# Norm weights applied to activations instead of matrices, and a front that runs by pairs of tiles

### Which function is being tuned?

```python
h = rms(x) * attn_norm_w
q, k, v = h @ Wq, h @ Wk, h @ Wv                       # 64, 64, 128 columns
glog = log_sigmoid(h @ Wgk1 @ Wgk2 + bgk2) / 16        # per channel decay
o = gla_chunk(q * 16**-0.5, k, v, glog)                # 4 heads
o = rms(o, per head) * gnorm_w * silu(h @ Wg)
x2 = o @ Wo + x
n = rms(x2) * mlp_norm_w
x = layernorm(x + x2 + (silu(n @ W_gate) * (n @ W_up)) @ W_down)
hid = gelu(x @ bin(w1).T + b1)                         # bin(w) = mean|w| * sign(w), per row
out = layernorm(x + hid @ bin(w2).T + b2)
```

### Which lines change?

- Wq, Wk, Wv, Wg, Wo, W_gate and W_up are loaded where they are used, and no matrix is scaled. `anw` and `mnw` multiply in the copies of the transposes out of PSUM, `gnw` in the product with the root (`normed`), and the factor 16**-0.5 of the queries goes into the epsilon of the head norm (`eps_o`).
- Mixed columns of W_gate and W_up come by five small DMAs into `w_mix`.
- Chunk 0 is transposed and copied by pairs of tiles, the second pair in bank 3; its first two value tiles stand ahead of `project_g(0)`.
- The values of chunk 1 stand ahead of gates 2 and 3, the queries of chunk 0 ahead of decay 0.
- Copies of `gk1T` and of the decay weights move from VectorE to ScalarE; the preparation of `dsum` and some z steps move back in VectorE's order; half of the zeroing of `att` moves back on ScalarE; fewer `keep_busy`.

```diff
-            keep_busy(3)
-            turn_x(0)
+            keep_busy(1)
             pe.wait_ge(S["gk1T_ok"], 1)
             pe.wait_ge(gk2_w_in, 16)
             pe.matmul(bank(6)[:, 0:DK], gk1T[:, :], gk2_in[:, :], start=True, stop=True).then_inc(S["gkw_ps"], 1)
             keep_busy(1)
+            turn_x0(0)
+            keep_busy(2, half)
+            project_vz(0, 0, 1)
+            turn_x0(1)
+            project_vz(0, 1, TB)
             project_g(0)
             turn_x(1)
-            project_vz(0)
+            project_vz(0, TB, TC)
+            project_g(1)
             turn_x(2)
-            project_g(1)
+            project_vz(1)
             turn_x(3)
             project_g(2)
             project_g(3)
-            project_vz(1)
             project_vz(2)
             project_vz(3)
+            project_qk(0)
             decay(0)
-            project_qk(0)
             decay(1)
...
+            def copy_xT0(a):
+                act.wait_ge(S["xT_pe"], a + 1)
+                act.activation(xT[:, 0, halves(a)], xT_ps(0, a * TB)[:, halves(a)], ACT.Copy, scale=anw[:, 0:1])\
+                    .then_inc(S["xT_ok"], 1)
...
-            scale_x()
+            act.wait_ge(S["gk1T_ps"], 1)
+            act.activation(gk1T[:, :], bank(6)[0:R, 0:P], ACT.Copy).then_inc(S["gk1T_ok"], 1)
+            act.wait_ge(S["gkw_ps"], 1)
+            act.activation(w_vz[:, DV:VZ], bank(6)[:, 0:DK], ACT.Copy).then_inc(S["w_z_ok"], 1)
             act.wait_ge(anw_in, 16)
-            act.wait_ge(vg_w_in, 32)
-            act.activation(w_g[:, :], w_in[:, 2 * DK + DV:2 * DK + 2 * DV], ACT.Copy, scale=anw[:, 0:1])\
-                .then_inc(S["w_g_ok"], 1)
-            copy_xT(0)
-            act.activation(w_vz[:, 0:DV], w_in[:, 2 * DK:2 * DK + DV], ACT.Copy, scale=anw[:, 0:1])\
-                .then_inc(S["w_v_ok"], 1)
+            copy_xT0(0)
+            copy_xT0(1)
+            copy_xT(1)
             silu_g(0)
-            copy_xT(1)
+            silu_g(1)
             copy_xT(2)
-            silu_g(1)
             copy_xT(3)
...
+            squares_x(0, 0, TB)
+            squares_x(0, TB, TC)
+            squares_x(1, 0, TB)
+            scale_x(0, 0, TB)
...
+            z_start(0)
+            z_negative(0)
             dve.wait_ge(S["up_to_ok"], 1)
             dve.tensor_scalar(dsum[0:half, 1:P + 1], dsum[0:half, 1:P + 1], -1.0 / GATE_NORMALIZER, None, ALU.add)
...
-            prepare_o()
             mask(0, 0)
             mask(0, 1)
             make_state(0)
+            z_end(3)
             scale_qk(2)
-            prepare_mlp()
```

More of the change, by code:

```diff
@@ L62, in bank, with xT_ps @@
             return banks[:, i, :]
-        def xT_ps(c):
-            return bank(c % 2)
+        def xT_ps(c, t=0):
+            return bank(3 if c == 0 and t >= TB else c % 2)
         def g_ps(c):
@@ L112, in gla_block_and_binary_ffn @@
         eps = sb("eps", [P, 1])
+        eps_o = sb("eps_o", [P, 1])
         busy = sb("busy", [P, P])
         minus_half = sb("minus_half", [P, TC])
-        w_in = sb("w_in", [P, 2 * DK + 2 * DV])
         anw = sb("anw", [P, 1])
@@ L120, in gla_block_and_binary_ffn @@
         z_bias = sb("z_bias", [P, DK])
-        wo_in = sb("wo_in", [P, D])
         gnw = sb("gnw", [P, 1])
@@ L134, in gla_block_and_binary_ffn @@
         w_o = sb("w_o", [P, D])
-        w_gu = sb("w_gu", [P, 2 * IB])
-        w_mix = sb("w_mix", [P, 2 * P])
-        w_ups = sb("w_ups", [P, half])
+        w_mix = sb("w_mix", [P, 2, P])
         w_down = sb("w_down", [P, NI + 1, D])
@@ L195, in gla_block_and_binary_ffn @@
         x_in = [sem(f"x_in{b}") for b in range(NB)]
-        anw_in, attn_w_in, vg_w_in, gk1_w_in, gk2_w_in = sem("anw_in"), sem("attn_w_in"), sem("vg_w_in"), sem("gk1_w_in"), sem("gk2_w_in")
+        anw_in, qk_w_in, gk1_w_in, gk2_w_in = sem("anw_in"), sem("qk_w_in"), sem("gk1_w_in"), sem("gk2_w_in")
+        g_w_in, v_w_in = sem("g_w_in"), sem("v_w_in")
         z_bias_in, wo_w_in, mlp_w_in = sem("z_bias_in"), sem("wo_w_in"), sem("mlp_w_in")
         down_w_in, ffn_w_in, out_done = sem("down_w_in"), sem("ffn_w_in"), sem("out_done")
-        w12_in = sem("w12_in")
+        w12_in, gnw_in, mnw_in = sem("w12_in"), sem("gnw_in"), sem("mnw_in")
         k_in = [sem(f"k_in{c}") for c in range(NC)]
@@ L203, in gla_block_and_binary_ffn @@
         for name in ("eps_ok", "ident_ok", "consts_zero", "up_to_ok", "same_zero", "dsum_ok",
-                     "causal_ok", "att_zero", "keT_zero", "gk1T_ps", "gk1T_ok", "gkw_ps", "w_qk_ok", "w_v_ok", "w_z_ok",
-                     "w_g_ok", "warm_ok", "w_o_ok", "w_gu_ok", "half_ok", "sign1_ok",
+                     "causal_ok", "att_zero", "keT_zero", "gk1T_ps", "gk1T_ok", "gkw_ps", "w_z_ok",
+                     "warm_ok", "half_ok", "sign1_ok",
                      "sign2_ok", "abs1_ok", "alpha1_ok", "abs2_ok", "alpha2_ok", "bin2_ok", "sign1T_ps", "sign1T_ok", "bin2T_ps", "bin2T_ok"):
             S[name] = sem(name)
-        for name in ("xve_ok", "xrs_ok", "xh_dve", "xh_act", "xT_pe", "xT_ok", "g_pe", "gs_ok", "vz_pe",
+        for name in ("xve_ok", "xrs_ok", "xh_dve", "xT_pe", "xT_ok", "g_pe", "gs_ok", "vz_pe",
                      "v_ok", "v_act", "zb_ok", "zna_ok", "ze_ok", "zl_ok", "glog_ok", "dec_pe", "dec_ok", "qk_pe", "qk_ok", "k_ok",
@@ L268, in _ @@
             sp.dma_start(z_bias[:, :], bgk2.partition_broadcast(P)).then_inc(z_bias_in, 16)
-            sp.dma_start(w_in[:, 0:DK], Wq).then_inc(attn_w_in, 16)
-            sp.dma_start(w_in[:, DK:2 * DK], Wk).then_inc(attn_w_in, 16)
+            sp.dma_start(w_qk[:, :, 0, :], Wq.rearrange("p (h d) -> p h d", d=HD)).then_inc(qk_w_in, 16)
+            sp.dma_start(w_qk[:, :, 1, :], Wk.rearrange("p (h d) -> p h d", d=HD)).then_inc(qk_w_in, 16)
             sp.dma_start(w1_in[:, :, :], w1.rearrange("(p j) d -> p j d", p=P)).then_inc(w12_in, 16)
             sp.dma_start(w2_in[:, :], w2).then_inc(w12_in, 16)
-            sp.dma_start(wo_in[:, :], Wo).then_inc(wo_w_in, 16)
+            sp.dma_start(w_o[:, :], Wo).then_inc(wo_w_in, 16)
             for h in range(H):
-                sp.dma_start(gnw[h * E:(h + 1) * E, :], gnorm_w.rearrange("(e a) -> e a", a=1)).then_inc(wo_w_in, 16)
+                sp.dma_start(gnw[h * E:(h + 1) * E, :], gnorm_w.rearrange("(e a) -> e a", a=1)).then_inc(gnw_in, 16)
             sp.dma_start(b1_col[:, :], b1.rearrange("(p j) -> p j", p=P)).then_inc(ffn_w_in, 16)
@@ L279, in _ @@
             sp.dma_start(gu_in[:, I:2 * I], W_up).then_inc(mlp_w_in, 16)
-            sp.dma_start(mnw[:, :], mlp_norm_w.rearrange("(p a) -> p a", a=1)).then_inc(mlp_w_in, 16)
+            sp.dma_start(mnw[:, :], mlp_norm_w.rearrange("(p a) -> p a", a=1)).then_inc(mnw_in, 16)
+            g_rest, u_rest = W_gate[:, IB:I], W_up[:, IB:IB + HP]
+            sp.dma_start(w_mix[:, 0, 0:half], g_rest[:, HP:IR]).then_inc(mlp_w_in, 16)
+            sp.dma_start(w_mix[:, 0, half:IR], g_rest[:, 0:HP]).then_inc(mlp_w_in, 16)
+            sp.dma_start(w_mix[:, 0, IR:P], u_rest).then_inc(mlp_w_in, 16)
+            sp.dma_start(w_mix[:, 1, 0:HP], u_rest).then_inc(mlp_w_in, 16)
+            sp.dma_start(w_mix[:, 1, HP:P], g_rest).then_inc(mlp_w_in, 16)
             for j in range(2):
@@ L322, in _ @@
                     .then_inc(S["xrs_ok"], 1)
-            pool.wait_ge(S["w_qk_ok"], 1)
+            pool.wait_ge(S["zna_ok"], 1)
             pool.memset(w_down[:, 2:4, :], 0.0).then_inc(S["down_zero"], 1)
@@ L394, in turn_x, with turn_x0 @@
             def turn_x(c):
-                pe.wait_ge(S["xh_dve"], c + (1 if c == 0 else 2))
+                pe.wait_ge(S["xh_dve"], c + 2)
                 if c >= 2:
-                    pe.wait_ge(S["xT_ok"], c - 1)
+                    pe.wait_ge(S["xT_ok"], c)
                 for t in range(TC):
[L399 to L402, removed]
                     ins = pe.transpose(xT_ps(c)[:, cols(t)], xh[:, c * TC + t, :], ident[:, :])
+                ins.then_inc(S["xT_pe"], 1)
+            def turn_x0(a):
+                pe.wait_ge(S["xh_dve"], a + 1)
+                for t in range(a * TB, (a + 1) * TB):
+                    ins = pe.transpose(xT_ps(0, t)[:, cols(t)], xh[:, t, :], ident[:, :])
                 ins.then_inc(S["xT_pe"], 1)
@@ L407, in project_g @@
                 if c == 0:
-                    pe.wait_ge(S["w_g_ok"], 1)
-                pe.wait_ge(S["xT_ok"], c + 1)
+                    pe.wait_ge(g_w_in, 16)
+                pe.wait_ge(S["xT_ok"], c + 2)
                 if c >= 2:
@@ L412, in project_g, with project_vz @@
                 pe.matmul(g_ps(c), w_g[:, :], xT[:, c, :], start=True, stop=True).then_inc(S["g_pe"], 1)
-            def project_vz(c):
+            def project_vz(c, a=0, z=TC):
                 if c == 0:
-                    pe.wait_ge(S["w_v_ok"], 1)
+                    pe.wait_ge(v_w_in, 16)
                     pe.wait_ge(S["w_z_ok"], 1)
-                pe.wait_ge(S["xT_ok"], c + 1)
+                    pe.wait_ge(S["xT_ok"], 1 + a // TB)
```

(100 more changed lines are left out.)

### What did one profiled run look like?

The page is one execution under the profiler, slowest core; times in us unless marked ns, Lnnn a source line. Parts: engine busy times, 40 slices in busy tenths (PEclk is TensorE's granted clock), DMA queues, the critical chain, the costliest instruction groups (busy, mean ns, idle before and its releaser), DMA issues.

```text
span 108.4 us, 2360 instructions
## 1 busy us (share of the span) xinstructions
PE 102.9 (95%) x807; PEld 79.0 (73%) x807; DVE 78.9 (73%) x277; ACT 64.5 (60%) x126; POOL 43.2 (40%) x79
## 2 busy tenths in 40 slices
PE   5999999999999999999999999999999999999940
PEld 5966589676868787855486667467689999999930
DVE  2989919999587787649856964796888575656891
ACT  4754688873375797879652361427486657555350
POOL 6666040005050517401999455046046553030570
PEclk9999999999999999999999999999999999999999
DMA  2965440002202000000000000000000000303015
GB/s 56 279 178 182 119 113 19 0 2 46 45 10 45 7 6 0 0 6 0 0 3 0 0 3 6 0 0 0 0 0 0 0 0 6 97 0 97 0 35 161
DMA packets 7659, 4.12 MB, mean 38 GB/s; under 512 B 1888, under 2 KB 7200, under 8 KB 7648
## 3 DMA queue, kind: packets, MB, share of 16 engines
q1 hardware_dynamic: 6896, 3.77, 12.7%
q10 hardware_dynamic: 752, 0.21, 0.8%
HBM read 2.54 MB, written 1.05 MB: 33 GB/s over the span
## 4 chain that ended last, share of the span: by engine, by line
PE 93%; DVE 3%; issue 1%; POOLq 1%; POOL 0%; DVEq 0%
PE banks L608 10%; PE banks L647 10%; PE banks L573 10%; PE banks L581 6%; PE banks L423 5%; PE banks L671 5%; PE banks L480 4%; PE banks L503 4%; PE banks L439 4%; PE banks L412 4%; PE banks L633 3%; PE banks L635 3%; PE banks L531 3%; PE banks L451 3%; PE banks L521 3%; PE banks L403 2%
## 5 line engine op out<-in xcount | busy, mean ns | idle before, releaser
L903 ACT ACTIVATE hid<-banks,b_col,alpha 128x512 f32<-128x512 f32 x16 | 12.2, 776 | 7.6 <-PE banks L635 7.6
L332 POOL TENSOR_SCALAR_AFFINE_SELECT att<-att 128x256 f32<-128x256 f32 x16 | 6.1, 408 | 21.7 <-ACT att L823 21.7
L647 PEld LDWEIGHTS banks<-bin2T,hid 128*128 128x128 f32 x96 | 12.4, 191 | 0.9
L647 PE MATMUL banks<-bin2T,hid 128*128 128x128 f32 x96 | 12.6, 275 | 0.0
L608 PEld LDWEIGHTS banks<-w_down,act_T 128*128 128x128 f32 x64 | 8.2, 191 | 4.1 <-issue 4.0
L384 POOL TENSOR_TENSOR ln_rs<-ln_ve,minus_half 128x1 f32<-128x1 f32 (+1 forms) x7 | 5.3, 754 | 11.9 <-DVE ln_ve L1273 11.8
L868 ACT ACTIVATE gate_s<-banks 128x512 f32<-128x512 f32 x8 | 4.7, 596 | 8.2 <-PE banks L573 8.2
L380 POOL TENSOR_TENSOR k_up<-qk,b_row 128x128 f32<-128x128 f32 x16 | 7.0, 467 | 5.4 <-DVE qk L1245 5.4
L608 PE MATMUL banks<-w_down,act_T 128*128 128x128 f32 x64 | 8.6, 278 | 0.0
L573 PE MATMUL banks<-nT,w_gu 128*128 128x512 f32 x16 | 8.2, 593 | 0.0
L581 PE MATMUL banks<-nT,w_gu 128*128 128x512 f32 x16 | 8.2, 592 | 0.0
(11 more groups left out here) (157 smaller groups left out, 257.0 us busy)
## 6 DMA issues: line engine op xcount, KB each, us to landing
xs<-_attn_hidden_states_dram SPq DMA_DIRECT2D x8, 128.0 KB, 3.1
out_dram<-xh SPq DMA_DIRECT2D x3, 256.0 KB, 2.3
w_in<-in_L_ffn_w_dram SPq DMA_DIRECT2D x2, 256.0 KB, 3.2
k_up<-qk SPq DMA_DIRECT2D x12, 32.0 KB, 2.0
out_dram<-xh SPq DMA_DIRECT2D x3, 64.0 KB, 2.2
gu_in<-in_L_attn_W_gate_dram SPq DMA_DIRECT2D x1, 176.0 KB, 3.3
gu_in<-in_L_attn_W_up_dram SPq DMA_DIRECT2D x1, 176.0 KB, 3.3
w_down<-in_L_attn_W_down_dram SPq DMA_DIRECT2D x2, 64.0 KB, 2.9
```

The lines of the kernel that those rows point to most:

```text
L332: ins = pool.affine_select(out=part, in_=part, compare_op=ALU.is_ge, fill=0.0, base=0, pattern=[[0, TB], [1, P]], channel_multiplier=-1)
L647: ins = pe.matmul(ffn_ps(c, t), hid[:, n % 4, cols(t)], bin2T[:, j, :], start=(j == 0 and t == 0), stop=(j == NF - 1), skip_group_check=True)
L903: act.activation(hid[:, n % 4, :], hid_ps[n % 3], ACT.Gelu, bias=b1_col[:, j:j + 1], scale=alpha1[:, j:j + 1]).then_inc(S["hid_ok"], 1)
```

### How fast was the old version?

| | us |
|---|---|
| median of 3 runs (range) | 110.43 (110.22 to 110.5) |
| profiled execution, own time | 110.14 |
| its span in the trace | 108.4 |
| PE busy | 102.9 (95%) |
| DVE busy | 78.9 (73%) |
| ACT busy | 64.5 (60%) |
| POOL busy | 43.2 (40%) |

### What happened to the run time?

New time over old: 1.0094, so slower.

The changed kernel takes 111.47 us (median of 4, 111.27 to 113.13) beside 110.33 us for the kernel before on the same chip; the ratio is 1.0094, 95% interval 1.0072 to 1.0116. It is slower by about 1.1 us. In some executions of the kernels whose front goes by pairs, matmuls in part of the first 14 us take up to twice their usual time and the whole is 1 to 2.6 us longer; the 113.13 us is taken for one of them and is left out of the ratio.

What follows compares the result with a forecast made beforehand. TensorE, 95% busy, bounds the kernel. About 0.7 us won at the start is given back at the decays: decay 1 0.45 us late, less 0.1 to 0.15 us from VectorE, giving 110.8 us, range 110.1 to 111.5.

Steps and rivals of the forecast that it cites:

- Scalings are worth next to nothing: VectorE and ScalarE: taking scalings off them gains next to nothing by itself, as TensorE is 95% busy.
- Direction and place of the loss: Decays: decay 0 near 18.8 us instead of 18.38, decay 1 near 20.65, 0.45 late; slower by over 0.3%: chance 0.42.
- The gates' end: Last gate projections on TensorE: end near 14.95 us instead of 14.34, chunk 1's values now being ahead of gates 2 and 3.
- 6.51 + 1.4 + 0.25: TensorE from 6.7 us to the gates' end: old work 6.51 us, chunk 1's values 1.4, second pair's transposes 0.25.
- the 0.7 us that the early value tiles win: Front: first value tile near 6.7 us, two tiles done by 7.9, so about 0.7 us won there.
- From the gates' end to decay 1: Chain over SiLU, table load, softplus: 3.76 us from gates' end to log gates; then 1.83 us from decay to decay.
- The queries leave the gap ahead of decay 1 unfilled: Between the decays: with queries ahead of decay 0, nothing fills the wait for its exponential; 1.83 us from decay to decay.
- Give-back of 0.1 to 0.15 us by the lighter VectorE: First masks, after the decays: the lighter VectorE gives 0.1 to 0.15 us back; later stages stay dense and unchanged.

### Why was the prediction right in direction and short in size?

The main cause of the 1.1 us: with the values of chunk 1 ahead of the last two gates and the first queries ahead of the first decay, TensorE runs out of work while the chain gate, SiLU, table load, softplus, decay 0, exponential is still running. It waits 0.20 us ahead of decay 0 and 0.78 us ahead of decay 1, and decay 1 starts at 21.36 us instead of 20.21. The order alone, put into the kernel before with everything else untouched, took 111.48 us against 110.18 for that kernel and showed the same two waits; TensorE's old order throughout, with the unscaled matrices kept, took 110.07 us.

- **Scalings are worth next to nothing.** Held. VectorE had 2.9 us less work in the changed kernel (0.9 us of it because the preparation of `dsum` ran shorter at its new place); with TensorE's old order kept, all this made the kernel 0.2% faster (0.9979, interval 0.9965 to 0.9993).
- **Direction and place of the loss.** Held: late gates, late decays, 110.8 us forecast with a range of 110.1 to 111.5, and 111.47 measured, at the range's upper edge. The forecast loss of about 0.4 us is a third of the measured 1.1; that the time still lies inside is owed to the width of the range and not to the sum.
- **The gates' end: the mis-sized term.** Between the first value tile and the end of the gates the prediction allowed "about 0.1 us of waits". The tile started at 6.81 us (forecast near 6.7), the gates ended at 15.61 (forecast near 14.95). The prediction's terms without waits (6.51 + 1.4 + 0.25) make 8.16 us and the trace took 8.80, so some 0.64 us went into waits. They are for ScalarE's copies: by pairs, there is too little between a transpose and the projection that needs its copy. Gate 0 stands idle 0.33 us for the second pair's copy; gate 1 starts at 10.56, with the two value tiles ahead of it begun at 9.62 and worth 0.65 us, so some 0.29 us late; its copy runs 9.82 to 10.51. Most of the 0.7 us that the early value tiles win is thus given back within the front. The kernel before, with nothing but the order of values and queries changed, ended its gates at 15.64 us.
- **What the new front costs where the decays do not hide it.** With values and queries put back and matmuls on zeros in the front's waits, the shorter executions took 110.58 to 110.65 us, 0.4 us more than the kernel before. A trace of that kernel has gate 2 waiting 0.39 us for the copy of chunk 2, whose transposes the change put behind gate 1. Whether that or the pairs make the 0.4 us stays open.
- **From the gates' end to decay 1.** Forecast 3.85 us to decay 0 and 1.83 to decay 1; measured 3.82 and 1.93. This link was read rightly from the rows of before.
- **The queries leave the gap ahead of decay 1 unfilled.** True, but filling it alone wins nothing: with the queries alone put back behind decay 0 the two waits became one of 1.06 us ahead of decay 0, the way from the gates' end to decay 1 took 5.76 us against 5.75, and no execution was under 111.57 us.
- **What the prediction missed: either move is enough.** It took the values' place as the cause. With the values alone put back, decay 0 stood behind values and queries at 19.78 us without a wait, decay 1 followed at 21.61, and the time was 111.56 us, against 111.47 for the changed kernel. Decay 1 is held by the later of two things, the gates' chain or TensorE's own queue ahead of decay 0; the change made both late by about the same, so that undoing one shows nothing.
- **Give-back of 0.1 to 0.15 us by the lighter VectorE.** Missed: decay 1 is 1.15 us late and the first MLP gate 1.19. The trace of the changed kernel lists no wait of TensorE behind decay 1 that a lighter VectorE could shorten.

### What carries over to other kernels?

Where two engines hand a long chain to and fro, put its links first in the queue of the engine that is full, and the work that nobody waits for behind them: early work is only worth what it lets the next long chain start earlier. When one move shows no effect on being undone, undo it together with its neighbour before calling it harmless: two bounds of equal height hide each other. And splitting a stage in halves pays only if there is other work between each half and the copy it waits for: here gate 0 waited 0.33 us for the second half's copy.

### What did the runs show of the hardware?

**A scale read from a tile makes ScalarE's copy longer.** Copies of one transposed chunk out of PSUM took 0.60 us with no scale; with the norm weight as scale they take 0.69. ScalarE's timelines of the kernel before and of the changed kernel, one row of each:

```profile
9.55 0.60 ACT L786 ACTIVATE xT<-banks 128x512 f32<-128x512 f32 x1
...
9.82 0.69 ACT L803 ACTIVATE xT<-banks,anw 128x512 f32<-128x512 f32 x1 [1.72 <-PE banks L404]
```

The Trainium skill (ScalarE: Activation LUTs, "What ACT_TABLE_LOAD costs") puts about 93 ns on each per-partition pointer operand; the trace agrees with 0.09 us.

**The same VectorE instruction took 1.10 us and 0.22 us.** The preparation of `dsum` (64x128) ran at 2.65 us in the kernel before, while GpSimd worked through a select and a memset, and took 1.10 us; behind the first z step of the changed kernel, with GpSimd idle until 12.26 us, it takes 0.22. VectorE's timelines of the kernel before and of the changed kernel, one row of each:

```profile
2.65 1.10 DVE L1143 TENSOR_SCALAR dsum<-dsum 64x128 f32<-64x128 f32 x1 [0.92 <-POOL dsum L312]
...
12.11 0.22 DVE L1166 TENSOR_SCALAR dsum<-dsum 64x128 f32<-64x128 f32 x1
```

The Trainium skill (SBUF — State Buffer, "SBUF: two separate sides") says that VectorE in a two-port mode and GpSimd exclude each other on a shared port pair for a whole instruction. The two rows fit it if this instruction runs in such a mode; no run here isolates it.

**TensorE's clock in the front differs from execution to execution.** In the profile of the changed kernel with the queries of chunk 0 alone put back behind decay 0, TensorE stood 0.72 us waiting for a scaled tile; the value tile at 7.55 us then took 0.77 us to the next row, against 0.40 in the changed kernel. The windows of that kernel (busy us and instructions by engine, granted clock, DMA share, GB/s):

```profile
8.00:10.00 2.00, 1.98 (x7) 1.42 (x7) 2.00 (x15) 0.47 (x1) 1.30 (x2) 0.50 0.98 272
```

A granted clock of 0.50 is 1.2 GHz of the 2.4; from 12 us on it is 1.00 again. In the profile with the values of chunk 1 put back behind the last gates as well, gate 0 took 2.04 us instead of 1.10 with the granted clock shown as 1.00 and no wait recorded ahead of it, so that column alone does not tell. With matmuls on zeros in the front's waits besides, 6 of 10 executions still ran 1.6 us longer than the other 4. The front by pairs is not the only one with such times: the kernel before took 113.94 us in one of 19 executions, against a median of 110.18; no trace of that one was kept. The Trainium skill (TensorE: Matmul & The Clock Gate, "Part 1: The HAM clock gate") says that the number of matmuls at the lower level varies between runs of the same kernel; the two groups of times fit that. What decides between them here stays open.
